# VectorE waits for a count of GpSimd's gathers between its one-hots

## The chip, the cores and the metric

The kernel runs on one core of one Trainium2 chip. The metric is the device time of one execution in microseconds. Five engines share the core: TensorE (PE, matmuls; PEld is its weight load), VectorE (DVE), ScalarE (ACT), GpSimd (POOL) and SyncE (SP). Each runs its own instruction stream in order, and the streams meet at semaphores.

## The reference

A recommendation tower over 512 samples. 26 tables of 1,000 to 125,000 rows with 128 columns are looked up by id; the 26 rows and the dense features of a sample make 27 vectors. All 351 pairwise dot products go, with the dense features, through three dense layers.

```python
e = jnp.stack([tbl_0[ids[:, 0]], tbl_1[ids[:, 1]], ...
], axis=1)                                               # 512 x 26 x 128
combined = jnp.concatenate([dense_features[:, None, :], e], axis=1)
interactions = jnp.einsum('bfd,bgd->bfg', combined, combined)
iu, ju = jnp.triu_indices(27, k=1)
z = jnp.concatenate([dense_features, interactions[:, iu, ju]], axis=1)
h = jnp.concatenate([z, dense_features], axis=1)         # 512 x 607
h = jnp.maximum(h @ W_top1 + b_top1, 0.0)                # 512
h = jnp.maximum(h @ W_top2 + b_top2, 0.0)                # 256
y = h @ W_top3                                           # 512 x 1
```

## The kernel before

**Two ways to look up.** Eleven small tables (1,000 or 1,250 rows) are looked up on PE as a product with one-hot columns. The table is loaded whole by SP in chunks of 128 rows; ACT copies it to `hi` (L344, a rounded copy), DVE takes `lo = raw - hi` (`low_part`, L515), and PE multiplies both with a one-hot matrix of the ids (`lookup`, L710 and L713; `last_lookup`, L730 and L734). DVE makes a one-hot matrix of one chunk for two tables by comparing the ids with row numbers (`one_hots`, L533; `last_one_hots`, L546); ACT makes the last chunk of each group. The tables go in groups: one, two, two, two, and the last four together in two halves of the batch. Eight one-hot buffers are in use, and DVE waits for PE (`onehot_used`) before it writes one again.

The other fifteen tables are gathered by GpSimd: 60 indirect DMAs (L260), each of 128 rows of 512 bytes into one slot of `rows`. `rows` has eight buffers of a unit each; a unit is mostly three gathers, so 24 gathers can be issued before the ninth unit has to wait for PE's transposes of the first (`unit_done`). In this document gather n is the n-th of the 60 in the order of issue. PE transposes each unit (`unit_transpose`, L752), ACT puts it into the feature tile `feat` (L398, L404).

**The rest.** The batch has four tiles of 128. For each, PE makes the dot products as 4 x 64 small matmuls (`gram_products`, L761), DVE turns them (`turn`, L562), ACT and DVE pack the pairs, PE transposes them (L773) and runs the layers (L778, L785, L835, L842).

**The order.** All streams are written out by hand. On POOL: some constants, then the 60 gathers, with no wait but for the index and for free buffers. On DVE: constants and the index (L610), then one-hots and low parts from L623 to L654, then the tiles. On PE: the lookups with the unit transposes between them (L859 to L876), from L881 on the gram products of the first tile between the last lookups. The gram product (0, 0) comes after `unit_transpose(6)` and the first two chunks of the second half of the last group; `unit_transpose(7)` comes after gram product (0, 3). SP loads a table into the ring `raw` once DVE has made the `lo` of the one that lay there (`lo_ready`, L285).

Of the kernel before, what the change touches and what calls it, by code (L numbers as in the profile page):

```python
# [100 lines left out]
    ORDER += members  # L101
assert len(ORDER) == len(set(ORDER)) == PAIRS
LATE = 14


UNITS = []
# [19 lines left out]
def tower(nc, ids_gather, ids_oh, dense, tables, gather_tables, w1_dense, w1_pairs, b1, w2, b2, w3, y):  # L126
    f32, f32r, i32 = mybir.dt.float32, mybir.dt.float32r, mybir.dt.int32
    ALU, ACT = mybir.AluOpType, mybir.ActivationFunctionType
    with ExitStack() as ctx:
# [3 lines left out]
        def sem(name):  # L133
            return ctx.enter_context(nc.semaphore(name))
# [72 lines left out]

        h1a_done, h1b_done, h1a_out, h1b_out = sem("h1a_done"), sem("h1b_done"), sem("h1a_out"), sem("h1b_out")
        h2a_done, h2b_done, h2a_out, h2b_out = sem("h2a_done"), sem("h2b_done"), sem("h2a_out"), sem("h2b_out")
        y_done, y_out, y_stored = sem("y_done"), sem("y_out"), sem("y_stored")  # L210

        def slot_of_all_rows(slot, b0, b1):
# [11 lines left out]
        def pads(t0, t1):  # L224

            return feat[:, t0:t1, :, :, F:FP].rearrange("d t q s f -> d (t q s) f")

        def hi_order(i, k):

            return PIECE_ORDER.index((i, k)) + 1  # L230
# [6 lines left out]
        def all_used(i):  # L237

            return GROUP_START[next(g for g, members in enumerate(GROUPS) if i in members) + 1]
# [3 lines left out]
        @block.gpsimd  # L243
        def _(pool):
            pool.iota(row_no_i[:, 0, 0:7], pattern=[[1, 7]], base=0, channel_multiplier=7).then_inc(row_no_i_ready, 1)
            pool.iota(row_no_i[:, 0, 7:8], pattern=[[1, 1]], base=7 * P, channel_multiplier=1).then_inc(row_no_i_ready, 1)
            pool.memset(ident[:, :], 0.0).then_inc(ident_ready, 1)
            pool.wait_ge(ident_ready, 1)
            pool.affine_select(out=ident[:, :], in_=ident[:, :], compare_op=ALU.not_equal, fill=1.0, base=0,
                               pattern=[[-1, P]], channel_multiplier=1).then_inc(ident_ready, 1)  # L250
            pool.iota(row_no_i[:, 1, 0:9], pattern=[[1, 9]], base=0, channel_multiplier=9).then_inc(row_no_i_ready, 1)
            pool.iota(row_no_i[:, 1, 9:10], pattern=[[1, 1]], base=9 * P, channel_multiplier=1).then_inc(row_no_i_ready, 1)
            pool.memset(pads(0, 1), 0.0).then_inc(pad_ready, 1)
            pool.wait_ge(index_ready, 1)
            for u, (t, r, first, count) in enumerate(UNITS):
                if u >= ROW_BUFS:
                    pool.wait_ge(unit_done, u - ROW_BUFS + 1)
                for m in range(count):
                    n = t * TILE_DMAS + first + m
                    pool.indirect_dma_start(  # L260
                        out=rows[:, u % ROW_BUFS, m, :], out_offset=None, in_=gather_tables,
                        in_offset=bass.IndirectOffsetOnAxis(ap=index[:, n:n + 1], axis=0)
                    ).then_inc(rows_landed[u % ROW_BUFS], 16)

        @block.sync
        def _(sp):
# [58 lines left out]
        def _(act):  # L325
# [82 lines left out]
            def pack_rectangles(starts):  # L408
                for a in starts:
                    n = min(PACK, F - a)  # L410
                    at = PACKED["rectangle", a]
                    step = nc.scalar.activation(packed[:, at:at + n * a].rearrange("p (g f) -> p g f", f=a),
                                                turned[:, a - 1:a - 1 + n, 0:a], ACT.Copy)
                return step

            def pack_tile(t):
                act.wait_ge(turned_ready, 2 * t + 1)
                if t:
                    act.wait_ge(zt_done, t)
                pack_rectangles([a for a in (*STARTS, F - 1) if a >= LATE])  # L420
                act.wait_ge(turned_ready, 2 * t + 2)
                pack_rectangles([a for a in STARTS if a < LATE]).then_inc(packed_a, 1)

# [85 lines left out]
        def _(dve):  # L509
            def low_part(i, k):  # L510
                if k == 0 and BEFORE[i] is not None:
                    dve.wait_ge(onehot_used, all_used(BEFORE[i]))
                dve.wait_ge(hi_ready, hi_order(i, k))
                a, b = RING_AT[i] + PIECES[i][k][0], RING_AT[i] + PIECES[i][k][1]
                nc.vector.tensor_tensor(lo[:, a:b], raw[:, a:b], hi[:, a:b].bitcast(f32),  # L515
                                        ALU.subtract).then_inc(lo_ready, 1)

            def one_hots(g, c0, c1):

                n = len(GROUPS[g])  # L520
                ids = ids_rep[:, g % ID_BUFS, 0:n, :]
                if c0 == 0 and g < 2:
                    dve.wait_ge(ids_rep_ready, (1, SPREAD)[g])
                elif c0 == 0:
                    dve.wait_ge(ids_rep_landed[g], 16)
                if g >= 2:
                    ids = ids.bitcast(i32)
                kind = 0 if CHUNKS[GROUPS[g][0]] == CHUNKS[0] else 1
                for c in range(c0, c1):
                    j = GROUP_START[g] + c  # L530
                    if j >= OH_BUFS:
                        dve.wait_ge(onehot_used, j - OH_BUFS + 1)
                    nc.vector.tensor_scalar(onehot[:, j % OH_BUFS, 0:n, :], ids, row_no[:, kind, c:c + 1], None,  # L533
                                            ALU.is_equal).then_inc(onehot_ready, 1)

            def last_one_hots(half, c0, c1):

                if half == 0 and c0 == 0:
                    dve.wait_ge(ids_rep_landed[len(GROUPS)], 16)
                    dve.wait_ge(ids_rep_landed[len(GROUPS) + 1], 16)  # L540
                first = len(GROUPS) % ID_BUFS
                ids = ids_rep[:, first:first + 2].rearrange("p g i b -> p (g i) b").bitcast(i32)
                for c in range(c0, c1):
                    j = HALF_START[half] + c
                    dve.wait_ge(onehot_used, j - OH_BUFS + 1)
                    nc.vector.tensor_scalar(onehot[:, j % OH_BUFS].rearrange("p i (k b) -> p (i k) b", k=2),  # L546
                                            ids[:, :, half * HALF_B:(half + 1) * HALF_B], row_no[:, 0, c:c + 1], None,
                                            ALU.is_equal).then_inc(onehot_ready, 1)
# [6 lines left out]
            def turn(t):  # L555

                dve.wait_ge(gram_done, (t + 1) * R)
                if t:
                    dve.wait_ge(packed_a, t)
                    dve.wait_ge(packed_v, t)  # L560
                for a, b in ((LATE, F), (1, LATE)):
                    nc.vector.transpose(turned[:, a - 1:b - 1, :], ps_gram_rows[t % 2][:, :, a - 1:b - 1]  # L562
# [21 lines left out]
            def h1_second_half(t):  # L584
                for m in range(M1 // 2, M1):
# [2 lines left out]
                    nc.vector.tensor_scalar(h1[:, m, :], h1_sums[t][m], b1_sb[:, m:m + 1], 0.0,  # L588
                                            ALU.add, ALU.max).then_inc(h1b_out, 1)

            def h2_second_half(t):
                dve.wait_ge(h2b_done, t + 1)
                if t == 0:
                    dve.wait_ge(w23_landed, 48)
                nc.vector.tensor_scalar(h2[:, 1, :], ps_zt[:, 0:P], b2_sb[:, 1:2], 0.0,
                                        ALU.add, ALU.max).then_inc(h2b_out, 1)
# [29 lines left out]
            low_part(0, 1)  # L626
            one_hots(0, 4, 6)
            low_part(0, 2)
            one_hots(0, 6, 8)
            one_hots(1, 0, 1)  # L630
            low_part(1, 0)
            low_part(2, 0)
            one_hots(1, 1, 3)
            low_part(1, 1)
            low_part(2, 1)
            one_hots(1, 3, 9)
            one_hots(2, 0, 2)
            low_part(3, 0)
            one_hots(2, 2, 3)
            low_part(4, 0)  # L640
            one_hots(2, 3, 7)
            one_hots(3, 0, 2)
            low_part(5, 0)
            one_hots(3, 2, 3)
            low_part(6, 0)
            one_hots(3, 3, 7)
            last_one_hots(0, 0, 2)
            low_part(7, 0)
            last_one_hots(0, 2, 3)
            low_part(8, 0)  # L650
            last_one_hots(0, 3, 7)
            low_part(9, 0)
            low_part(10, 0)
            last_one_hots(1, 0, 7)  # L654
            dve.wait_ge(w1_landed, 48)
            nc.vector.tensor_tensor(w1_dense_sb[:, 0, :], w1_dense_sb[:, 0, :], w1_dense_sb[:, 1, :],
                                    ALU.add).then_inc(dense_weights_ready, 1)
# [6 lines left out]
            pack_diagonals(1)  # L664
            h1_second_half(0)
            h2_second_half(0)
            y_evacuate(0)
            zt_evacuate(1)
            h1_second_half(1)
            h2_second_half(1)  # L670
            turn(2)
            pack_diagonals(2)
            y_evacuate(1)
            zt_evacuate(2)
            h1_second_half(2)
            h2_second_half(2)
            y_evacuate(2)
            turn(3)
# [311 lines left out]
```

## Time and profile before

| | |
|---|---|
| runs of the kernel before | 152.6, 154.01, 156.07 us (median 154.01) |
| profiled execution | 154.46 us, span 152.7 us |
| granted TensorE clock, mean over the span | 0.855 |
| busy: PE / PEld / DVE / ACT / POOL | 114.4 / 96.9 / 60.9 / 52.7 / 79.7 us |

The span runs from the first to the last instruction of the profiled execution. Lines of a timeline give the start and the duration of an instruction or of several alike (x7), in us from the span's start, with the engine, the line of the kernel, the operation, what it writes and reads, and in brackets the idle time of the engine just before it with what ended it. Instructions of one engine overlap by some 0.07 us, since the next one begins to read while the last one writes. The end of a gather's row is the end of its descriptors' making on GpSimd; the rows land later.

### The profile page before, as it was taken

How to read it: one execution, taken by the hardware profiler on the slowest of the kernel's cores; microseconds unless marked ns; L12 is line 12 of the kernel's file. 1: busy time of each engine (PE TensorE's matmuls, PEld its weight loads, DVE VectorE, ACT ScalarE, POOL GpSimd, SP SyncE). 2: the span in 40 equal slices, each digit the busy share in tenths (PEclk: the TensorE clock that was granted, in tenths of full speed). 3: DMA queues.
4: the chain of work that ended last, by engine and by line, in shares of the span. 5: the costliest groups of instructions: out<-in, count | busy, mean ns of one | idle time of the engine just before them, and what ended most of it. 6: DMA issues, size and time to landing. Idle time of an engine off the chain costs nothing.

```text
span 152.7 us, 3589 instructions
## 1 busy us (share of the span) xinstructions
PE 114.4 (75%) x1573; PEld 96.9 (64%) x1573; DVE 60.9 (40%) x122; ACT 52.7 (34%) x98; POOL 79.7 (52%) x71
## 2 busy tenths in 40 slices
PE   5998980699999695361112994956898999699694
PEld 4776760578889694341011993935897898697592
DVE  6999997079497494000000040002502214311521
ACT  4765640496696919000000010124132213413310
POOL 6789999788787877777770024065354200000000
PEclk9999999559999999555555599598579999999999
DMA  3899958218997111122220002011121100000000
GB/s 89 288 295 348 356 183 293 55 50 260 348 235 201 41 41 49 54 56 55 56 54 18 4 4 52 4 39 34 34 55 31 26 0 4 4 0 4 4 0 1
DMA packets 8224, 14.22 MB, mean 93 GB/s; under 512 B 2050, under 2 KB 4590, under 8 KB 8209
## 3 DMA queue, kind: packets, MB, share of 16 engines
q1 hardware_dynamic: 6289, 10.07, 21.3%
q0 software_dynamic: 1920, 3.94, 9.6%
q8 instruction: 12, 0.20, 0.5%
q14 instruction: 3, 0.02, 0.1%
HBM read 14.00 MB, written 0.00 MB: 92 GB/s over the span
## 4 chain that ended last, share of the span: by engine, by line
PE 53%; issue 18%; DMA 12%; ACT 9%; POOL 4%; DVE 2%; ACTq 0%
PE ps L761 13%; DMA rows<-in_gather_tables,index 11%; PE ps L785 8%; PE ps L730 6%; PE ps L752 5%; PE ps L734 5%; PE ps L835 5%; POOL rows L260 4%; PE ps L710 3%; PE ps L713 3%; ACT hi L344 3%; PE ps L778 2%; PE ps L773 2%; ACT onehot L379 1%; ACT onehot L377 1%
## 5 line engine op out<-in xcount | busy, mean ns | idle before, releaser
L260 POOL DMA_INDIRECT rows<-in_gather_tables,index x60 | 78.0, 1300 | 39.5 <-PE ps L752 22.7
L761 PE MATMUL ps<-feat 128*32 128x26 f32 x1024 | 21.1, 205 | 23.8 <-issue 21.5
L761 PEld LDWEIGHTS ps<-feat 128*32 128x32 f32 x1024 | 15.9, 121 | 29.9 <-issue 26.0
L404 ACT ACTIVATE feat<-ps 128x384 f32<-128x384 f32 (+2 forms) x17 | 8.5, 504 | 66.0 <-PE ps L752 64.8
L710 PE MATMUL ps<-onehot,hi 128*128 128x512 f32 (+2 forms) x60 | 26.6, 444 | 0.6 <-DVE onehot L533 0.6
L713 PE MATMUL ps<-onehot,lo 128*128 128x512 f32 (+2 forms) x60 | 25.7, 428 | 0.0
L533 DVE TENSOR_SCALAR onehot<-ids_rep,row_no 128x1024 fp32r<-128x1024 int32 (+2 forms) x31 | 19.4, 670 | 6.1 <-issue 5.2
L730 PE MATMUL ps<-onehot,hi 128*128 128x256 f32 (+1 forms) x64 | 19.4, 332 | 1.5 <-ACT onehot L379 1.3
L734 PE MATMUL ps<-onehot,lo 128*128 128x256 f32 (+1 forms) x64 | 17.9, 309 | 0.6 <-issue 0.6
L562 DVE STREAM_TRANSPOSE turned<-ps 128x416 f32<-128x416 f32 x8 | 4.5, 595 | 33.9 <-PE ps L761 33.9
L730 PEld LDWEIGHTS ps<-onehot,hi 128*128 128x128 f32 (+1 forms) x64 | 13.9, 217 | 2.6 <-ACT onehot L379 1.5
L752 PE MATMUL ps<-ident,rows 128*128 128x128 f32 x60 | 11.3, 305 | 5.6 <-DMA rows<-in_gather_tables,index 5.6
L710 PEld LDWEIGHTS ps<-onehot,hi 128*128 128x128 f32 (+2 forms) x60 | 12.9, 215 | 3.9 <-DVE onehot L533 1.0
L515 DVE TENSOR_TENSOR lo<-raw,hi 128x1024 fp32r<-128x1024 f32 (+3 forms) x15 | 14.2, 964 | 1.1 <-issue 1.1
L785 PE MATMUL ps<-pairsT,w_pairs_sb 117*128 117x128 f32 x96 | 14.2, 292 | 0.4 <-DVE pairsT L581 0.4
L713 PEld LDWEIGHTS ps<-onehot,lo 128*128 128x128 f32 (+2 forms) x60 | 12.7, 212 | 2.6
L734 PEld LDWEIGHTS ps<-onehot,lo 128*128 128x128 f32 (+1 forms) x64 | 14.1, 220 | 0.2 <-issue 0.2
L344 ACT ACTIVATE hi<-raw 128x1024 fp32r<-128x1024 f32 (+3 forms) x15 | 12.2, 852 | 4.9 <-DMA raw<-in_tbl 4.9
L785 PEld LDWEIGHTS ps<-pairsT,w_pairs_sb 117*128 117x128 f32 x96 | 12.9, 205 | 0.7 <-DVE pairsT L581 0.6
L752 PEld LDWEIGHTS ps<-ident,rows 128*128 128x128 f32 x60 | 7.3, 151 | 7.3 <-DMA rows<-in_gather_tables,index 6.0
L546 DVE TENSOR_SCALAR onehot<-ids_rep,row_no 128x1024 fp32r<-128x1024 int32 x14 | 9.6, 747 | 4.2 <-issue 4.2
L588 DVE TENSOR_SCALAR h<-ps,b_sb 128x128 f32<-128x128 f32 x8 | 2.5, 347 | 14.4 <-PE ps L785 14.4
(53 smaller groups left out, 95.2 us busy)
## 6 DMA issues: line engine op xcount, KB each, us to landing
raw<-in_tbl SPq DMA_DIRECT2D x8, 448.0 KB
ids_rep<-in_ids_oh SPq DMA_DIRECT2D x4, 512.0 KB, 5.8
rows<-in_gather_tables,index POOLq DMA_INDIRECT x60
w_pairs_sb<-in_w_pairs SPq DMA_DIRECT2D x1, 702.0 KB
raw<-in_tbl SPq DMA_DIRECT2D x2, 320.0 KB
raw<-in_tbl SPq DMA_DIRECT2D x2, 256.0 KB
w_dense_sb<-in_w_dense SPq DMA_DIRECT2D x1, 512.0 KB
w_sb<-in_w SPq DMA_DIRECT2D x1, 512.0 KB
```

The source lines that it names most:

```text
L260: pool.indirect_dma_start(out=rows[:, u % ROW_BUFS, m, :], out_offset=None, in_=gather_tables, in_offset=bass.IndirectOffsetOnAxis(ap=inde ...
L344: nc.scalar.activation(hi[:, at + a:at + b], raw[:, at + a:at + b], ACT.Copy).then_inc(hi_ready, 1)
L515: nc.vector.tensor_tensor(lo[:, a:b], raw[:, a:b], hi[:, a:b].bitcast(f32), ALU.subtract).then_inc(lo_ready, 1)
L533: nc.vector.tensor_scalar(onehot[:, j % OH_BUFS, 0:n, :], ids, row_no[:, kind, c:c + 1], None, ALU.is_equal).then_inc(onehot_ready, 1)
L546: nc.vector.tensor_scalar(onehot[:, j % OH_BUFS].rearrange("p i (k b) -> p (i k) b", k=2), ids[:, :, half * HALF_B:(half + 1) * HALF_B], r ...
L710: nc.tensor.matmul(ps_lookup[g][:, j], hi[0:k, RING_AT[i] + c], matrix, start=(c == 0), stop=False)
L713: last = nc.tensor.matmul(ps_lookup[g][:, j], lo[0:k, RING_AT[i] + c], matrix, start=False, stop=(c == CHUNKS[i] - 1))
L730: nc.tensor.matmul(ps_last[half][j][:, k], hi[0:rows_of, RING_AT[i] + c], matrix, start=(c == 0), stop=False)
L734: last = nc.tensor.matmul(ps_last[half][j][:, k], lo[0:rows_of, RING_AT[i] + c], matrix, start=False, stop=(c == LAST_CHUNKS - 1))
L752: last = nc.tensor.transpose(ps_unit[u % 2][:, m * P:(m + 1) * P], rows[:, u % ROW_BUFS, m, :], ident[:, :])
L761: last = nc.tensor.matmul(ps_gram_rows[t % 2][s * Q:(s + 1) * Q, q, 0:G1], feat[:, t, q, s, :], feat[:, t, q, s, 1:F], start=True, stop=True)
L785: last = nc.tensor.matmul(h1_sums[t][m], w1_pairs_sb[:, c, m * P:(m + 1) * P], pairsT[:, c, :], start=False, stop=(c == PAIR_CHUNKS - 1))
```

## The change

A constant `PACED = 27` and a semaphore `gathers_issued` are new. Behind each of the first 27 gathers GpSimd issues a nop that adds one to the semaphore. DVE gets 25 waits, from 2 to 27 gathers, between its one-hots and low parts; some runs of one-hots are split for that. Nothing else changes, and no instruction of DVE changes its place.

```diff
+PACED = 27
...
+        gathers_issued = sem("gathers_issued")
...
                         in_offset=bass.IndirectOffsetOnAxis(ap=index[:, n:n + 1], axis=0)
                     ).then_inc(rows_landed[u % ROW_BUFS], 16)
+                    if 3 * u + m + 1 <= PACED:
+                        pool.engine_nop().then_inc(gathers_issued, 1)
...
+            def let_gathers_in(n):
+
+                dve.wait_ge(gathers_issued, n)
...
             low_part(0, 2)
+            let_gathers_in(2)
             one_hots(0, 6, 8)
             one_hots(1, 0, 1)
+            let_gathers_in(3)
             low_part(1, 0)
             low_part(2, 0)
+            let_gathers_in(4)
             one_hots(1, 1, 3)
             low_part(1, 1)
+            let_gathers_in(5)
             low_part(2, 1)
-            one_hots(1, 3, 9)
+            let_gathers_in(6)
+            one_hots(1, 3, 6)
+            let_gathers_in(7)
+            one_hots(1, 6, 9)
+            let_gathers_in(9)
             one_hots(2, 0, 2)
+            let_gathers_in(10)
             low_part(3, 0)
+            let_gathers_in(11)
             one_hots(2, 2, 3)
             low_part(4, 0)
-            one_hots(2, 3, 7)
+            let_gathers_in(12)
+            one_hots(2, 3, 5)
+            let_gathers_in(13)
+            one_hots(2, 5, 7)
+            let_gathers_in(14)
             one_hots(3, 0, 2)
+            let_gathers_in(15)
             low_part(5, 0)
+            let_gathers_in(16)
             one_hots(3, 2, 3)
             low_part(6, 0)
-            one_hots(3, 3, 7)
+            let_gathers_in(17)
+            one_hots(3, 3, 5)
+            let_gathers_in(18)
+            one_hots(3, 5, 7)
+            let_gathers_in(19)
             last_one_hots(0, 0, 2)
+            let_gathers_in(20)
             low_part(7, 0)
+            let_gathers_in(21)
             last_one_hots(0, 2, 3)
             low_part(8, 0)
-            last_one_hots(0, 3, 7)
+            let_gathers_in(22)
+            last_one_hots(0, 3, 5)
+            let_gathers_in(23)
+            last_one_hots(0, 5, 7)
+            let_gathers_in(24)
             low_part(9, 0)
+            let_gathers_in(25)
             low_part(10, 0)
-            last_one_hots(1, 0, 7)
+            let_gathers_in(26)
+            last_one_hots(1, 0, 3)
+            let_gathers_in(27)
+            last_one_hots(1, 3, 7)
```

## Rows read from the trace of the kernel before

**Rows 1.** The page: its span, and the chain that ended last, by engine.

```profile
span 152.7 us, 3589 instructions
...
PE 53%; issue 18%; DMA 12%; ACT 9%; POOL 4%; DVE 2%; ACTq 0%
```

**Rows 2.** The waits of PE: total us, times, longest us.

```profile
PE ps L761 <- issue: 21.5, 29, 1.9
PE ps L752 <- DMA rows<-in_gather_tables,index: 5.6, 1, 5.6
```

**Rows 3.** The timeline of POOL up to gather 7 (start us, us, what).

```profile
1.36 0.29 POOL L249 TENSOR_SCALAR_AFFINE_SELECT ident<-ident 128x128 f32<-128x128 f32 x1 [0.16 <-POOL ident L247]
...
1.70 0.13 POOL L252 IOTA row_no_i<- 128x1 int32 x1
...
10.87 15.55 POOL L260 DMA_INDIRECT rows<-in_gather_tables,index  x1 [0.30 <-issue]
26.73 0.95 POOL L260 DMA_INDIRECT rows<-in_gather_tables,index  x1 [0.30 <-issue]
```

**Rows 4.** The timeline of DVE from 10 to 31 us.

```profile
10.37 1.54 DVE L515 TENSOR_TENSOR lo<-raw,hi 128x640 fp32r<-128x640 f32 x2
...
13.17 1.54 DVE L515 TENSOR_TENSOR lo<-raw,hi 128x640 fp32r<-128x640 f32 x2
14.64 5.38 DVE L533 TENSOR_SCALAR onehot<-ids_rep,row_no 128x1024 fp32r<-128x1024 f32 x8
...
21.74 1.20 DVE L515 TENSOR_TENSOR lo<-raw,hi 128x1024 fp32r<-128x1024 f32 x1
22.88 2.72 DVE L533 TENSOR_SCALAR onehot<-ids_rep,row_no 128x1024 fp32r<-128x1024 int32 x4
30.78 0.75 DVE L533 TENSOR_SCALAR onehot<-ids_rep,row_no 128x1024 fp32r<-128x1024 int32 x1 [5.18 <-issue]
```

**Rows 5.** The timeline of PE: after its first stand, and at its return to speed.

```profile
28.06 0.90 PE L752 MATMUL ps<-ident,rows 128*128 128x128 f32 x3 [5.60 <-DMA rows<-in_gather_tables,index]
...
83.72 0.86 PE L761 MATMUL ps<-feat 128*32 128x26 f32 x45 [0.44 <-issue]
```

**Rows 6.** The timeline of POOL: gathers 18, 23, 25, 27, 28, 45 and 46.

```profile
42.73 1.50 POOL L260 DMA_INDIRECT rows<-in_gather_tables,index  x1 [0.30 <-issue]
...
50.23 1.96 POOL L260 DMA_INDIRECT rows<-in_gather_tables,index  x1 [0.30 <-issue]
...
53.75 1.42 POOL L260 DMA_INDIRECT rows<-in_gather_tables,index  x1 [0.30 <-issue]
...
56.80 1.03 POOL L260 DMA_INDIRECT rows<-in_gather_tables,index  x1 [0.30 <-issue]
58.13 1.02 POOL L260 DMA_INDIRECT rows<-in_gather_tables,index  x1 [0.30 <-issue]
...
79.47 0.94 POOL L260 DMA_INDIRECT rows<-in_gather_tables,index  x1 [0.30 <-issue]
90.55 0.95 POOL L260 DMA_INDIRECT rows<-in_gather_tables,index  x1 [10.14 <-PE ps L752]
```

**Rows 7.** Busy time by stretch: length, PE, PEld, DVE, ACT, POOL, clock, DMA, GB/s.

```profile
65.00:84.00 19.00, 5.28 (x45) 3.34 (x48) 0.00 (x0) 0.00 (x0) 11.75 (x13) 0.50 0.18 46
84.00:90.00 6.00, 6.00 (x188) 5.49 (x181) 0.15 (x1) 0.00 (x0) 0.00 (x0) 0.64 0.02 5
90.00:95.00 5.00, 3.01 (x76) 2.34 (x74) 1.45 (x6) 0.53 (x1) 2.84 (x3) 1.00 0.15 38
95.00:100.00 5.00, 5.00 (x125) 4.58 (x123) 0.00 (x0) 1.28 (x7) 0.94 (x1) 0.66 0.02 5
```

**Rows 8.** The timeline of DVE from 42 to 59 us.

```profile
42.19 1.22 DVE L515 TENSOR_TENSOR lo<-raw,hi 128x1024 fp32r<-128x1024 f32 x1
...
48.99 2.39 DVE L515 TENSOR_TENSOR lo<-raw,hi 128x1024 fp32r<-128x1024 f32 x2 [1.12 <-issue]
...
53.60 4.74 DVE L546 TENSOR_SCALAR onehot<-ids_rep,row_no 128x1024 fp32r<-128x1024 int32 x7 [2.23 <-issue]
```

## The prediction

> **What bounds the kernel now.** I read the page's span and chain first, then PE's waits, then the timelines of POOL, DVE and PE side by side, and last the busy time by stretch.
>
> The chain is half PE, and 18% of it is "issue", time in which PE waits for nothing that the profile shows [rows 1]. Among PE's waits that is 21.5 us at the gram products (L761); the next is one wait of 5.6 us for gathered rows [rows 2]. So there are two places to understand.
>
> The first is the sixth gather. A free gather takes 0.95 us; the sixth starts at 10.87 and takes 15.55, so it ends at 26.42 [rows 3]. During all of it DVE works without a pause, from before 10.87 on to 22.88 + 2.72 = 25.60 [rows 4]. The gather ends 0.82 us after DVE falls idle. PE, which needs it for the second unit's transposes, stands from 22.46 until 28.06 [rows 5].
>
> The second is the stretch from 58 to 84 us. POOL issues gathers 28 to 45, at 58.13 to 79.47, one each 1.25 us, and then has to wait for the transposes of the eighth unit: its next one is at 90.55 [rows 6]. From 65 to 84, PE runs 45 matmuls in 19 us; from 84 to 90, with no gather, 188 in 6 us [rows 7]. The pattern returns: 76 matmuls in 90 to 95 with three gathers, 125 in 95 to 100 with one [rows 7]. PE takes up speed at 83.72 [rows 5], 3.3 us after gather 45 ends (79.47 + 0.94 = 80.41). I do not know why gathers starve PE, only that the rows say so. What follows 83.72 is a chain of PE, ACT and DVE with the last 15 gathers triggered by PE itself, and it should move as a block. So the end of the kernel hangs on the end of gather 45, and that on the end of gather 27, 56.80 + 1.03 = 57.83, since the 18 gathers between need only their 1.25 us each [rows 6] and buffers that PE has freed by then.
>
> My sum is therefore: time = 154.46 (the profiled execution: span 152.7 and 1.76 around it) + (new end of gather 27 − 57.83). The median of the runs, 154.01, is 0.3% from that.
>
> **How gathers and DVE hold each other.** A gather that starts inside a DVE instruction ends 0.82 us after that instruction does. Gather 18 ends at 42.73 + 1.50 = 44.23, and the lo subtraction ended at 42.19 + 1.22 = 43.41; gather 23 ends at 52.19, the second subtraction at 51.38 [rows 6, 8]. It slips in between one-hots that run back to back: in the seven from 53.60 to 58.34, three gathers (25 to 27) ran, the first in 1.42, the last in 1.03 us [rows 6, 8]. DVE is not slowed by them: those seven have a pitch of (4.74 − 0.75) / 6 = 0.665 us, one alone takes 0.75 [rows 4, 8]. Only gather 6 was never let in.
>
> Here a rule speaks against the rows. The Trainium skill (SBUF — State Buffer, section Who interferes with whom) says that a tensor_tensor takes only the read side of the port pair that DVE shares with GpSimd, and infers that it does not hold up descriptor generation. The trace disagrees: gathers 18 and 23 waited for subtractions, to the hundredth. By the rule each of the five lone subtractions below would cost about 0.9 us less, and the time would be some 4.6 us lower.
>
> **The change part by part.** Up to the wait for gather 6 DVE's order and times stay: gathers 2 to 5 end before DVE asks for them. DVE ends the second pair of subtractions at 13.17 + 1.54 = 14.71 [rows 4] and now waits. Gather 6, held until then, ends at 14.71 + 0.82 = 15.53. That takes away 10.89 us. Its rows landed 1.6 us after its end before (28.06), so PE, which asks at about 22.5, need not stand for them; what is late next is DVE itself.
>
> From here DVE and POOL run in step, 20 steps for 21 gathers. Two costs are unknown.
> - From a gather's end to DVE's next start, through the new nop and a semaphore. The nearest row is POOL's own wait on its memset, 0.16 us; bounds are 0 and the 0.30 that POOL takes between two gathers [rows 3]. I take 0.16.
> - The nop on POOL's own path: between 0 and 0.13, a small iota [rows 3]. I take 0, since the next gather is held by DVE anyway. If DVE restarts later than POOL, that cover is gone and it costs up to 21 × 0.13 = 2.7 us.
>
> DVE restarts 0.16 after a gather ends, the next gather starts after 0.30, so it always falls into DVE's first instruction. A step that begins with a one-hot takes 0.16 + 0.75 + 0.82 = 1.73 us; a lone subtraction 0.16 + 1.22 + 0.82 = 2.20. There are 5 lone subtractions (11.0 us) and 11 steps of 1.73 (19.0). Behind each of the three groups of one-hot and subtraction, DVE does not wait and the gather falls into the next group: 1.80 each by the same rule (5.4). The step with two gathers (8 and 9) takes 2.66, since gather 8 starts in the last one-hot of the group before and gather 9 in the second of its own. Sum 38.1, so gather 27 ends at 15.5 + 38.1 = 53.6, and 57.83 − 53.6 = **4.2 us are gained**. By the bounds of the handover, 20 × 0.16 = 3.2 less or 20 × 0.14 = 2.8 more: 50.4 to 56.4.
>
> Behind DVE's waits stand its own one-hots and subtractions, for which PE waits, and SP's loads of tables 7 to 10. The fourth long subtraction is done at about 25.9 rather than 21.74 + 1.20 = 22.94 [rows 4], so PE will idle some 3.4 us there; but it stood until 28.06 before, so it is still earlier. DVE's last one-hot comes at about 57 instead of 53.60 + 4.74 = 58.34 [rows 8]. Thus the first gram product begins about when it did, and gather 45 alone sets the gain: 154.46 − 4.2 = **150.3 us**.
>
> **The rivals.**
> - *Held through the whole group (slower).* What happened to gather 6 happens in each step: the gather gets in only when DVE stops. Then a step costs 0.16 + group + 0.82. The groups between gathers 6 and 27 are three of three one-hots (2.08 each), nine of two (1.41), three of one-hot and subtraction (1.88) and five subtractions: 30.7 us. So 30.7 + 20 × 0.98 + 1.25 for the second gather of one step = 51.6, gather 27 ends at 67.1, and the time is 154.46 + 9.3 = **163.8**. For it: gather 6 over 14.7 us [rows 3, 4]. Against: gathers 25 to 27 [rows 6, 8]. A held step costs what its group has beyond the first instruction, 0.89 us on average over the 15 groups with more than one; 5 such steps eat the gain. The Trainium skill (the same section) states this rule: the port pair is an exclusive lock for the whole instruction and the other side blocks fully. The trace shows it within single instructions, and over a run of them once.
> - *The waits hardly bite (much faster).* The handover takes over 0.30, the next gather starts on an idle DVE and runs its 0.95 [rows 3] beside the group. A cycle of 1.25 is shorter than nearly every group, and gather 27 ends with DVE's own work: 15.5 + 0.2 + 30.7 = 46.4, gain 11.4, **143.0**. Against it: the 0.16.
> - *PE's starvation is not the gathers' doing (same).* Then only DVE's 1 to 2 us at the last one-hots count: **153**. Against: rows 7, read above.
> - *The count runs ahead of the descriptors (same).* If the nop passes while a gather is held, the waits are open early, gather 6 stays stuck, and the time is 154 to 155. No row shows a nop.
>
> **How the numbers follow.** Chances: my sum 0.50, with its own range 147 to 153 (the two ends of the handover); hardly biting 0.17; held through 0.17; the two same cases 0.16 together. Two per cent of 154.46 is 3.1 us, about what a measurement of this kernel can tell from no change: 151.4 and 157.5. Of my sum 0.38 lies under 151.4 and 0.12 within. Faster 0.38 + 0.17 = 0.55, same 0.12 + 0.16 = 0.28, slower 0.17. The range reaches from the hardly biting case, 142, to 157, which takes in a handful of held steps beyond the break-even; the fully held case (0.13 or so) and a little below 142 are left out.
>
> **What would show it.** Right: the sixth gather ends near 15.5; gathers 7 to 27 come each 1.7 to 2.2 us and the 27th ends at 50 to 56; PE speeds up some 3 us after gather 45. Wrong: gathers after 6 that end 0.82 after the last instruction of a group (held through), gathers each 1.25 us while DVE works (hardly biting), a nop's count ahead of its gather, or a PE that crawls with no gather in flight, or runs freely beside them.

## The result and the profile after

The changed kernel takes 143.48 us (median; 141.08 to 145.15) beside 154.12 us before (152.6 to 156.07). The ratio is 0.928, with a 95% interval from 0.922 to 0.935: it is faster by 7.2%, some 10.6 us. The forecast was 150.3, in a range from 142 to 157. The profiled execution takes 143.06 us with a span of 141.2. Ratios with an interval use undisturbed runs alone; the profiled executions of e1, e5, e8 and e9 were slower ones, so their total times are not compared.

Lines have moved: gathers are L263, the new nop L268, the subtractions L520, the one-hots L538 and L551, the lookups L749 and L752, the last lookups L769 and L773, the unit transposes L791, the gram products L800.

The page of the changed kernel, its span and its chain (before: [rows 1]), and the waits of PE that answer to [rows 2]:

```profile
span 141.2 us, 3634 instructions
...
PE 58%; POOL 13%; another core or an unknown queue 10%; issue 9%; ACT 5%; DVE 3%; POOLq 0%; ACTq 0%; DVEq 0%
```

```profile
PE ps L769 <- ACT onehot L384: 7.7, 1, 7.7
PE ps L800 <- issue: 5.7, 13, 0.5
```

The wait for gathered rows (5.6 us) is gone, and the 21.5 us of "issue" at the gram products have become 5.7. New is one wait of 7.7 us for a one-hot of ACT.

The timeline of POOL in the changed kernel: gathers 3, 6, 7, 10, 11, 13, 14, 17, 27, 28, 36, 37 and 46 (before: [rows 3, 6]).

```profile
6.32 4.70 POOL L263 DMA_INDIRECT rows<-in_gather_tables,index  x1 [0.30 <-issue]
...
14.67 1.10 POOL L263 DMA_INDIRECT rows<-in_gather_tables,index  x1 [0.30 <-issue]
16.07 1.33 POOL L263 DMA_INDIRECT rows<-in_gather_tables,index  x1 [0.30 <-issue]
...
20.36 1.33 POOL L263 DMA_INDIRECT rows<-in_gather_tables,index  x1 [0.31 <-issue]
22.00 1.80 POOL L263 DMA_INDIRECT rows<-in_gather_tables,index  x1 [0.30 <-issue]
...
25.74 0.94 POOL L263 DMA_INDIRECT rows<-in_gather_tables,index  x1 [0.30 <-issue]
26.99 1.01 POOL L263 DMA_INDIRECT rows<-in_gather_tables,index  x1 [0.30 <-issue]
...
30.97 0.94 POOL L263 DMA_INDIRECT rows<-in_gather_tables,index  x1 [0.30 <-issue]
...
44.48 0.94 POOL L263 DMA_INDIRECT rows<-in_gather_tables,index  x1 [0.30 <-issue]
45.73 0.94 POOL L263 DMA_INDIRECT rows<-in_gather_tables,index  x1 [0.30 <-issue]
...
56.30 0.94 POOL L263 DMA_INDIRECT rows<-in_gather_tables,index  x1 [0.30 <-issue]
57.94 0.94 POOL L263 DMA_INDIRECT rows<-in_gather_tables,index  x1 [0.70 <-remote]
...
81.10 0.94 POOL L263 DMA_INDIRECT rows<-in_gather_tables,index  x1 [7.48 <-PE ps L791]
```

The sixth gather ends at 14.67 + 1.10 = 15.77 instead of 26.42. Gather 3 is now the one that sticks, 4.70 us, until DVE pauses. Gather 27 ends at 44.48 + 0.94 = 45.42 instead of 57.83, which is 12.4 us earlier. Gather 46 starts at 81.10 instead of 90.55, only 9.45 us earlier, and the kernel ends 11.4 us earlier. So some 3 us are lost between gathers 27 and 46, and 2 come back behind them.

The timeline of DVE in the changed kernel (before: [rows 4, 8]):

```profile
11.09 1.56 DVE L520 TENSOR_TENSOR lo<-raw,hi 128x640 fp32r<-128x640 f32 x2 [0.89 <-POOLq L268]
...
20.12 1.42 DVE L538 TENSOR_SCALAR onehot<-ids_rep,row_no 128x1024 fp32r<-128x1024 int32 x2 [0.22 <-issue]
21.75 1.23 DVE L520 TENSOR_TENSOR lo<-raw,hi 128x1024 fp32r<-128x1024 f32 x1 [0.22 <-issue]
...
24.54 1.22 DVE L520 TENSOR_TENSOR lo<-raw,hi 128x1024 fp32r<-128x1024 f32 x1
25.67 4.18 DVE L538 TENSOR_SCALAR onehot<-ids_rep,row_no 128x1024 fp32r<-128x1024 int32 x6
...
37.19 0.86 DVE L551 TENSOR_SCALAR onehot<-ids_rep,row_no 128x1024 fp32r<-128x1024 int32 x1 [1.05 <-PE ps L752]
```

DVE waits for the count only up to about 24 us. The six one-hots from 25.67 on run without a pause although two waits stand between them. From 37 us on DVE waits for PE.

Last the rows that show where the 3 us go: PE's transposes of the fifth unit, ACT's copy of them, PE's wait for ACT's one-hot, and the busy time from 46 to 58 us (columns as in [rows 7]).

```profile
41.03 0.49 PE L791 MATMUL ps<-ident,rows 128*128 128x128 f32 x3
```

```profile
57.70 0.52 ACT L409 ACTIVATE feat<-ps 128x384 f32<-128x384 f32 x1 [14.26 <-remote]
```

```profile
62.28 0.58 PE L769 MATMUL ps<-onehot,hi 104*128 104x256 f32 x1 [7.71 <-ACT onehot L384]
```

```profile
46.00:58.00 12.00, 4.32 (x13) 3.16 (x12) 2.26 (x3) 0.29 (x1) 8.86 (x10) 0.51 0.20 51
```

PE's records of the transposes end at 41.52, and ACT is let on to them at 57.70. In the 12 us from 46 PE runs 13 matmuls. Up to 54.57 that is the crawl of [rows 7] (45 in 19 us), now at the beginning of the row of gathers rather than at its end; from there to 62.28 PE stands for ACT's one-hot, which ACT makes only after the late copy of the fifth unit. So the new wait of 7.7 us is a consequence of that late copy. ACT is let on when GpSimd stops: gather 36 ends at 57.24, and gather 37 needs the buffer of that fifth unit.

### The profile page after: what moved, and what is told of

Its sections match the earlier page's. It is cut to its first block, busy times and chain, and to the rows that moved or that the text cites. A ratio compares the mean times of both kernels' runs of the same rounds, so it can differ in the third digit from the quotient of the medians.

```text
span 141.2 us, 3634 instructions
## 1 busy us (share of the span) xinstructions
PE 110.0 (78%) x1573; PEld 92.6 (66%) x1573; DVE 61.9 (44%) x122; ACT 52.7 (37%) x98; POOL 68.7 (49%) x71
## 4 chain that ended last, share of the span: by engine, by line
PE 58%; POOL 13%; another core or an unknown queue 10%; issue 9%; ACT 5%; DVE 3%; POOLq 0%; ACTq 0%; DVEq 0%
POOL rows L263 13%; PE ps L800 11%; PE ps L824 9%; PE ps L791 6%; PE ps L769 6%; PE ps L752 5%; PE ps L874 5%; PE ps L773 5%; PE ps L749 5%; PE ps L817 2%; PE ps L812 2%; ACT hi L349 1%; PE ps L881 1%; ACT feat L409 1%
## 5 line engine op out<-in xcount | busy, mean ns | idle before, releaser
L263 POOL DMA_INDIRECT rows<-in_gather_tables,index x60 | 67.0, 1116 | 39.1 <-PE ps L791 22.6
L769 PE MATMUL ps<-onehot,hi 128*128 128x256 f32 (+1 forms) x64 | 20.5, 344 | 11.5 <-ACT onehot L384 7.7
L749 PE MATMUL ps<-onehot,hi 128*128 128x512 f32 (+2 forms) x60 | 24.9, 414 | 1.3 <-DVE onehot L538 1.3
L752 PE MATMUL ps<-onehot,lo 128*128 128x512 f32 (+2 forms) x60 | 24.3, 405 | 1.4 <-DVE lo L520 1.4
L769 PEld LDWEIGHTS ps<-onehot,hi 128*128 128x128 f32 (+1 forms) x64 | 14.5, 227 | 13.6 <-ACT onehot L384 8.5
L800 PE MATMUL ps<-feat 128*32 128x26 f32 x1024 | 16.5, 197 | 8.1 <-issue 5.7
L773 PE MATMUL ps<-onehot,lo 128*128 128x256 f32 (+1 forms) x64 | 19.1, 322 | 3.0 <-issue 3.0
L800 PEld LDWEIGHTS ps<-feat 128*32 128x32 f32 x1024 | 12.9, 113 | 12.3 <-issue 7.9
L538 DVE TENSOR_SCALAR onehot<-ids_rep,row_no 128x1024 fp32r<-128x1024 int32 (+2 forms) x31 | 19.4, 676 | 1.4 <-POOLq L268 0.9
L520 DVE TENSOR_TENSOR lo<-raw,hi 128x1024 fp32r<-128x1024 f32 (+3 forms) x15 | 14.3, 969 | 8.3 <-issue 7.4
L773 PEld LDWEIGHTS ps<-onehot,lo 128*128 128x128 f32 (+1 forms) x64 | 14.6, 229 | 3.0 <-issue 3.0
L551 DVE TENSOR_SCALAR onehot<-ids_rep,row_no 128x1024 fp32r<-128x1024 int32 x14 | 10.3, 761 | 12.8 <-remote 7.2
L752 PEld LDWEIGHTS ps<-onehot,lo 128*128 128x128 f32 (+2 forms) x60 | 11.7, 194 | 4.9 <-DVE lo L520 2.7
L749 PEld LDWEIGHTS ps<-onehot,hi 128*128 128x128 f32 (+2 forms) x60 | 11.7, 195 | 4.3 <-DVE onehot L538 2.1
L349 ACT ACTIVATE hi<-raw 128x1024 fp32r<-128x1024 f32 (+3 forms) x15 | 12.4, 853 | 5.1 <-DMA raw<-in_tbl 5.0
L791 PE MATMUL ps<-ident,rows 128*128 128x128 f32 x60 | 10.9, 296 | 0.0
L791 PEld LDWEIGHTS ps<-ident,rows 128*128 128x128 f32 x60 | 7.2, 148 | 1.4 <-issue 0.5
```

What stands on the lines that cost most here:

```text
L263: pool.indirect_dma_start(out=rows[:, u % ROW_BUFS, m, :], out_offset=None, in_=gather_tables, in_offset=bass.IndirectOffsetOnAxis(ap=inde ...
L349: nc.scalar.activation(hi[:, at + a:at + b], raw[:, at + a:at + b], ACT.Copy).then_inc(hi_ready, 1)
L749: nc.tensor.matmul(ps_lookup[g][:, j], hi[0:k, RING_AT[i] + c], matrix, start=(c == 0), stop=False)
L752: last = nc.tensor.matmul(ps_lookup[g][:, j], lo[0:k, RING_AT[i] + c], matrix, start=False, stop=(c == CHUNKS[i] - 1))
L769: nc.tensor.matmul(ps_last[half][j][:, k], hi[0:rows_of, RING_AT[i] + c], matrix, start=(c == 0), stop=False)
L773: last = nc.tensor.matmul(ps_last[half][j][:, k], lo[0:rows_of, RING_AT[i] + c], matrix, start=False, stop=(c == LAST_CHUNKS - 1))
```

## The experiments

**Which of the waits bring the gain?** e1 keeps only the waits of before gather 7, e2 only those from gather 7 on, e3 none, though the nops stay. e7 keeps the single wait for gather 6.

```diff
 e1: let_gathers_in(2) ... let_gathers_in(6) stay
-            let_gathers_in(7) ... let_gathers_in(27)
 e2: let_gathers_in(7) ... let_gathers_in(27) stay
-            let_gathers_in(2) ... let_gathers_in(6)
 e3:
-            let_gathers_in(2) ... let_gathers_in(27)
 e7: let_gathers_in(6) stays
-            let_gathers_in(2) ... let_gathers_in(5)
-            let_gathers_in(7) ... let_gathers_in(27)
```

> The changed kernel with DVE's waits for gathers 2 to 6 alone; the 20 waits for 7 to 27 are taken out, the nops stay. Theory A (the whole gain is that one stuck gather is let in early; the later waits neither help nor cost): the sixth gather ends at about 15.5 us, gathers 7 to 27 then take about the 31.1 us that they took before (26.73 to 57.83), so gather 27 ends near 47 and the time is 143 to 146 us. Theory B (without the later waits a gather sticks again, as one did in the changed kernel at gather 3): one gather of some us among 7 to 27, and 147 to 154 us.

> The changed kernel with the 20 waits for gathers 7 to 27 alone; the five for 2 to 6 are taken out. Theory A: the stuck gather is let in at the first wait that is left, behind the first three one-hots of the second group, at about 17.5 us instead of 15.5, and up to gather 27 DVE and the gathers go in step as in the changed kernel: about 2 us more than it, 144 to 147 us. Theory B (each of the early waits counts, since a gather can stick at any of the first six and those behind it are then late too): gather 7 is due only after several more gathers, so DVE stands at its first wait for each gather that is missing, 1.25 us each, up to 149 us.

> The nops and the semaphore without any of DVE's waits. If the gain comes from the waits, this is the kernel before: a gather sticks until DVE's first pause at about 25.6 us and the time is 153 to 156 us. If it came from the nops (the gathers' start times shifted by 0.03 us each), no gather sticks and it is 143 to 147 us.

> The changed kernel with one of DVE's 25 waits: that for six gathers, ahead of the fourth one-hot of the second group. Theory A (all of the gain is that DVE pauses once, early enough for the stuck gather): the sixth gather ends 0.82 us after 14.7, at 15.5, and the time is that of the run with the waits 2 to 6, 142 to 146 us. Theory B (the waits for 2 to 5 are needed as well, because another gather than the sixth can stick): a gather among the first five ends late, the wait for six then stands for several gathers at 1.25 us each, and the time is 146 to 150 us.

| | median us | ratio to before | gather 6 ends | gather 27 ends |
|---|---|---|---|---|
| before | 154.12 | | 26.4 | 57.8 |
| changed | 143.48 | 0.922 to 0.935 | 15.8 | 45.4 |
| e1, waits up to 6 | 143.73 | 0.917 to 0.935 | 15.5 | 46.2 |
| e7, one wait | 145.37 (143.65 to 145.59) | | 15.4 | 46.1 |
| e2, waits from 7 | 147.9 | 0.945 to 0.963 | 17.5 | 47.9 |
| e3, no wait | 156.5 (154.28 to 158.01) | | 26.4 | 57.0 |

The timeline of POOL, gather 6, in e7, then in e2, then in e3:

```profile
10.76 4.66 POOL L263 DMA_INDIRECT rows<-in_gather_tables,index  x1 [0.30 <-issue]
```

```profile
10.82 6.65 POOL L263 DMA_INDIRECT rows<-in_gather_tables,index  x1 [0.30 <-issue]
```

```profile
10.81 15.55 POOL L263 DMA_INDIRECT rows<-in_gather_tables,index  x1 [0.30 <-issue]
```

The nops do nothing: e3 has the 15.55 us of [rows 3] to the hundredth, and its 156.5 us stand beside 155.67 of the kernel before on the same chip. One pause of DVE at the right place brings the end of gather 27 from 57 to 46. The twenty waits behind it take at most one more microsecond off that end and move the time by nothing that these runs can tell: e1's interval covers that of the changed kernel. Nor do they cost anything. For e7 there is no interval, since of the seven runs of the kernel before beside it one took 147.82 us and six 153.64 to 155.77 (the same holds for e8, e9 and e10); whether its 145.37 is worse than e1's 143.73 is not shown. In e2 DVE pauses two us later and the time is some 4 us longer.

**What slows PE while gathers run?** [rows 7] and the 13 matmuls above show the two together, not which causes which. e12 leaves gathers 28 to 45 out (PE's counts of landed rows are cut to match), e13 puts plain loads of the same size in their place, e8 (with e7's one wait) holds them until PE has transposed seven units.

```diff
 e12:
+                    if 9 <= u <= 14:
+                        continue
 e13, for gathers 28 to 45:
-                    pool.indirect_dma_start(out=rows[:, u % ROW_BUFS, m, :], ...)
+                    pool.dma_start(rows[:, u % ROW_BUFS, m, :], gather_tables[g * P:(g + 1) * P, :])
 e8:
-                    pool.wait_ge(unit_done, u - ROW_BUFS + 1)
+                    pool.wait_ge(unit_done, max(u - ROW_BUFS + 1, 7 if u > ROW_BUFS else 0))
```

> Leaves out gathers 28 to 45 altogether; the transposes of those units take what lies in the buffers, so only time is read. All waits are kept. Theory A (TensorE and its signals are slowed by the row of gathers that GpSimd issues): up to gather 27, at about 45.4 us, as in the changed kernel; from 46 us on TensorE issues over 60 matmuls in 4 us (13, 9, 8 and 4 in the changed kernel's crawl), ScalarE empties unit 5 before 50 us (57.7), and unit 8 is transposed before 65 us (81.1). Theory B (TensorE is slowed there by something else: its half clock, its one-hots, the loads of the tables): the crawl stays up to 55 us or later, and unit 5 comes after 54.

> Gathers 28 to 45 become plain loads of 128 rows of a table that lie in a row, issued by GpSimd into the same buffers with the same waits; the values are not those of the ids, so only time is read. Theory A (what slows TensorE goes with the indirect form: its descriptors, made on GpSimd one by one): GpSimd's loads take well under the 0.95 us of a gather each, and TensorE is free from 46 us on: over 60 matmuls in 4 us, unit 5 emptied before 50 us. Theory B (what slows it is the rows that land, or any transfer that GpSimd starts): 18 loads of the same 64 KB move as much, as early or earlier; the crawl stays up to 54 us or later.

> One wait, and gathers from the 28th on are held until PE has made the seventh unit's transposes; after that GpSimd waits as before. Theory P (PE crawls because gathers run): between 42 and 52 us, without gathers, PE keeps its speed; the seventh unit's transposes come at 50 to 54 us instead of 69, and the crawl begins only there, with 18 gathers in a row up to about 75 us. The time is then about that of the changed kernel, 138 to 145 us, since the crawl is moved and not taken away. If PE's crawl at 42 us comes from something else (the end of the table loads, the last group's lookups), it stays where it was, the gathers come behind it, and the time is 155 us or more.

e12 takes 130.75 us, e13 129.34 (one run each). Busy time by stretch in e12, then in e13:

```profile
46.00:58.00 12.00, 10.23 (x66) 9.18 (x65) 8.68 (x12) 7.01 (x10) 0.00 (x0) 0.78 0.03 8
58.00:64.00 6.00, 6.00 (x262) 5.36 (x263) 1.00 (x2) 3.03 (x5) 0.00 (x0) 1.00 0.01 3
```

```profile
46.00:58.00 12.00, 10.07 (x71) 9.36 (x71) 9.19 (x13) 7.41 (x11) 9.37 (x16) 0.92 0.30 90
58.00:64.00 6.00, 6.00 (x251) 5.36 (x250) 1.12 (x2) 3.16 (x5) 1.70 (x3) 1.00 0.16 36
```

ACT's copy of the fifth unit in e12, and GpSimd's first twelve plain loads in e13:

```profile
47.43 0.52 ACT L411 ACTIVATE feat<-ps 128x384 f32<-128x384 f32 x1 [1.85 <-remote]
```

```profile
45.86 7.35 POOL L265 DMA_DIRECT2D rows<-in_gather_tables  x12
```

Gather 27 ends at 45.42 us in the changed kernel, at 45.60 in e12 and at 45.84 in e13. Without the row of gathers behind it PE runs 66 matmuls where it ran 13, and unit 8 is transposed at 64.6 in e12 and 64.7 in e13; in the changed kernel at 80.6. The tables, the one-hots and their loads are the same in e12, so it is these eighteen gathers that cost the 16 us. ACT gets the fifth unit at 47.43, 10.3 us earlier than in the changed kernel. One number of the expectation was missed: over 60 matmuls in 4 us come from 56 us on (95 from 56 to 60 in e12). Before that PE runs lookups, of which 36 fill the 4 us from 54 to 58, and stands 1.07 us for ACT's one-hot, which is done at 51.96 in e12. e13 says that it isn't the transfer of 64 KB either: the plain loads come every 0.61 us, twice as dense as gathers, the core moves 90 GB/s from 46 to 58 us instead of 51, and PE is free beside them.

A row of gathers alone does not make the crawl, though. The kernel before in a stretch with gathers, then e7 in two stretches with four gathers each:

```profile
48.00:56.00 8.00, 6.73 (x56) 6.53 (x56) 4.79 (x6) 5.41 (x6) 6.48 (x6) 1.00 0.25 67
```

```profile
48.00:52.00 4.00, 4.00 (x21) 4.00 (x20) 0.00 (x0) 0.00 (x0) 3.08 (x4) 0.50 0.25 69
60.00:64.00 4.00, 1.55 (x4) 0.97 (x4) 0.03 (x1) 0.00 (x0) 2.89 (x4) 0.50 0.17 49
```

In e7 PE works without a pause from 48 to 52, beside gathers each 1.25 us; in the same row, from 60 to 64, it runs 4 matmuls. The granted clock is 0.50 (1.2 GHz) in both, so the clock is not what tells them apart. From 46 to 58 e7 has 41 matmuls and e1 39, with all their gathers, and e7 copies the fifth unit at 42.46. So the 13 matmuls and the late fifth unit are one execution's share of the crawl; what every profile with the full row shows is the late unit 8 (80.6 in the changed kernel, 81.5 in e1 and in e7). Why PE slows only from some gather of the row on, no run tells.

e8 took 151.93 to 157.0 us. It holds the gathers back and then lets them go in one row from 59.06 to 81.97. Its busy time by stretch:

```profile
64.00:84.00 20.00, 3.98 (x40) 2.67 (x36) 0.00 (x0) 0.00 (x0) 13.70 (x15) 0.57 0.19 52
84.00:92.00 8.00, 7.04 (x158) 6.25 (x158) 0.74 (x2) 0.27 (x1) 0.04 (x1) 0.59 0.01 2
```

The crawl has moved with the row, as expected. The time was not as expected: 138 to 145 us were forecast, and it is back where the kernel before was. The row is now one of 18 gathers without a break, and the seventh unit, before which it cannot start, was transposed at 58.3 instead of 50 to 54. Gather 27 ended as early as in e7. An early gather 27 alone is worth nothing if the row behind it stands in PE's way.

**Can the row be broken up?** e4 and e5 put a fill behind each gather from the 28th on, of 128x400 and 128x64 numbers; e6 lets GpSimd run three units less ahead of PE from the tenth unit on; e9 (with e7's one wait) two units less, e10 (the same) three less for the tenth to the thirteenth unit alone; e11 is e4 and e6 together.

```diff
 e4 (SPARE = 400), e5 (SPARE = 64):
+                    g = 3 * u + m + 1 - (u == NU - 1)
+                    if g >= SPACED_FROM:
+                        if g > SPACED_FROM:
+                            pool.wait_ge(spaced, g - SPACED_FROM)
+                        pool.memset(spare[:, :], 0.0).then_inc(spaced, 1)
 e6 (AHEAD = 3; e9 has 2; e10 has 3, only for u <= ROW_BUFS + 4):
-                    pool.wait_ge(unit_done, u - ROW_BUFS + 1)
+                    pool.wait_ge(unit_done, u - ROW_BUFS + 1 + AHEAD * (u > ROW_BUFS))
```

> The changed kernel with a fill of a spare tile of 128x400 on GpSimd behind each gather from the 28th on; nobody reads that tile. The fill is estimated at 0.5 us from the 0.74 us of a fill of 128x640, so these gathers come each 1.7 to 1.9 us instead of 1.25. Theory P (PE crawls when gathers follow each other at 1.25 us; in the changed kernel the crawl begins at 42 to 43 us, just when DVE no longer holds the gathers up): PE keeps its speed from 44 us on, ACT's stand of 14 us for the fifth unit's transposes goes, and the time falls by 8 to 15 us, to 129 to 135 us. Theory Q (PE crawls whenever gathers are in flight, at whatever pace): the crawl lasts until the buffers are full as before, which is now 9 x 0.5 = 4.5 us later, and the time rises by 2 to 5 us, to 146 to 149 us.

> The same with a fill of 128x64, estimated at 0.15 to 0.3 us with its wait, so that gathers from the 28th on come each 1.4 to 1.5 us. Theory P with a sharp bound at 1.25 us: as good as the fill of 400, 129 to 135 us. Theory P with a gradual bound: between it and the changed kernel, 135 to 142 us. Theory Q: 144 to 146 us.

> The changed kernel, in which the gathers of a unit from the tenth unit on (gather 28) wait for the transposes of the unit five before instead of eight before, so that POOL can run three units less ahead and stops earlier. Theory P and Q alike hold that the crawl ends when gathers stop: gathers 28 to 36 no longer run in one row while PE is in the last lookups, POOL stops after one unit at a time, and the crawl of 42 to 58 us shrinks to a few us at each unit: 130 to 138 us. If the crawl has nothing to do with gathers, it stays, and gathers that start later add to it: 143 to 150 us.

> One wait, and from the tenth unit on GpSimd may run six units ahead of PE's transposes instead of eight. Theory P: the crawl is cut as with five units ahead, and PE has more rows in hand in the second half: 135 to 140 us, better than with five. If the number of units ahead does not matter for the crawl: 142 to 146 us as with one wait alone.

> One wait, and GpSimd runs five units ahead for the units 10 to 13 only, and eight ahead again behind them. Theory P: the crawl at 42 to 58 us is cut as in the run with five units ahead throughout (eighth unit's transposes at about 69 us instead of 80.6), and the second half is not short of rows as there: 130 to 138 us. If a crawl comes back once the eight units ahead are allowed again (about nine gathers in a row), 138 to 144 us.

> The two changes that each took some us off the changed kernel, together: all waits, a fill of 128x400 on GpSimd behind each gather from the 28th on, and GpSimd three units less ahead of TensorE from the tenth unit on. Theory A (both take effect by breaking the rows of gathers, so the second finds little left to gain): 138 to 141.5 us, no faster than the better of the two (140.7 and 141.4) by more than 2 us. Theory B (they work at different places and add): the first took 2.8 us off, the second 2.1 to 4.6, so 136 to 138.5 us. Theory C (together they starve TensorE of rows in the second half, where the last gathers are then late): 143 us or more.

| | median us | ratio to before | unit 8 transposed at (start of its last transpose) |
|---|---|---|---|
| changed | 143.48 | 0.922 to 0.935 | 80.6 |
| e5, fill of 64 | 145.52 | 0.921 to 0.936 | 82.0 |
| e4, fill of 400 | 140.69 | 0.893 to 0.907 | 79.8 |
| e6, three units less | 141.4 | 0.905 to 0.919 | 68.7 |
| e9, two units less | 145.38 (140.52 to 147.14) | | 76.6 |
| e10, three less at first | 144.85 (140.96 to 147.17) | | 66.1 |
| e11, e4 and e6 | 135.05 (133.84 to 136.22) | 0.874 to 0.890 | 68.0 |

Busy time by stretch in e4, in e6 and in e11:

```profile
46.00:58.00 12.00, 6.06 (x20) 4.33 (x19) 4.99 (x5) 5.44 (x6) 10.91 (x14) 0.50 0.15 39
```

```profile
46.00:58.00 12.00, 10.34 (x64) 9.34 (x65) 8.44 (x12) 7.27 (x11) 7.55 (x7) 0.77 0.14 36
```

```profile
46.00:58.00 12.00, 9.64 (x54) 9.01 (x53) 8.93 (x10) 6.15 (x8) 9.92 (x12) 0.72 0.15 40
```

A fill of 64 is too small: gathers come each 1.27 to 1.28 us where nothing holds them, and unit 8 is as late as in the changed kernel (82.0 beside 80.6). A fill of 400 makes it 1.55 to 2.0 us and takes 2.85% off. In its profile units 6 and 7 are transposed 5.5 us earlier than in the changed kernel (57.84 and 63.42 instead of 63.30 and 69.09), but the row then runs on to gather 45 (75.38), PE pauses beside it between its gram products up to 75.8, 0.3 to 0.5 us each time, and the lead is 0.8 us at the transposes of unit 8, 1.6 at those of unit 9 and 2.0 at the last. That the fill caused the early lead is not shown: e1 and e7, without a fill, have unit 6 at 48 us. The 140.69 lies between what the two theories had asked for, so neither held as it stood. Three units less ahead end the crawl before unit 8 (64 matmuls; 66 without gathers), and unit 8 comes 11.9 us earlier. Of that 4.6 us are left at the last transposes. PE waits for no gathered rows meanwhile; its "issue" time at the gram products is 10.5 us instead of 5.7. The forecasts of e6 (130 to 138 us), e9 (135 to 140) and e10 (130 to 138, or up to 144) were all too low, the last by under a microsecond. e10 shows the other side of the same thing; its busy time by stretch:

```profile
56.00:68.00 12.00, 10.49 (x345) 9.23 (x344) 3.34 (x9) 4.57 (x8) 4.58 (x5) 1.00 0.08 22
68.00:80.00 12.00, 4.63 (x39) 3.33 (x39) 0.00 (x0) 0.00 (x0) 9.26 (x10) 0.63 0.21 56
```

With the lead cut for four units only, PE runs 345 matmuls in 12 us; then gathers 37 to 48 have all their buffers free, run in one row from 66.69 to 81.35, and PE crawls beside them. e9's profile was one in which gather 3 stuck for 8.97 us; it says nothing on the lead.

Together, in e11, the two add within what the runs can tell: the fill had taken 2.85% of the time before off the changed kernel, the shorter lead 1.6%, and 0.928 − 0.029 − 0.016 = 0.883 against 0.882 measured, each ratio with an interval of some 0.007 to either side. It is the fastest kernel here that does all the work, 12% under the kernel before, with an interval below that of the changed kernel. It stands 4 to 6 us above e12 and e13, in which eighteen gathers are left out or replaced.

## Why the prediction was right, and where it was wrong

**Right: the sixth gather, in the changed kernel by luck.** Forecast to end at 15.53, it ended at 15.77, and PE's stand of 5.6 us [rows 5] is gone. But the way there was another: DVE was to meet gathers 2 to 5 without waiting, and it waited 0.89 us for gather 3. That one stuck, and the same 0.82 us after DVE's pause it was through (DVE paused at 8.68 + 1.53 = 10.21, the gather ended at 6.32 + 4.70 = 11.02); gather 6 then started inside DVE's second pair of subtractions and took 1.10. The case that was forecast is that of e1, where the sixth gather ends at 10.87 + 4.66 = 15.53, to the hundredth:

```profile
10.87 4.66 POOL L263 DMA_INDIRECT rows<-in_gather_tables,index  x1 [0.30 <-issue]
```

That one pause of DVE lets this gather in is confirmed by e7, and that the nops do not by e3. That it is gather 6 is not a law.

**The prices were right, the count of them was wrong.** Handover: 0.07 us (gather 6 ends at 15.77, DVE starts at 15.84), inside the bounds of 0 to 0.30, not the 0.16 taken. Nop: nothing, as taken; between two gathers there are still 0.30 us. A held one-hot step was forecast at 1.73 and measured 1.64 (0.07 + 0.75 + 0.82; gather 10 to 11), a held lone subtraction 2.20 against 2.10 (gather 11 to 12).

**Wrong: "it always falls into DVE's first instruction", 20 steps in step.** This is the step that failed, and the reason why the gain was put at 4.2 us, while gather 27 ended 12.4 us earlier. The term was 38.1 us from gather 6 to gather 27 and measured 45.42 − 15.77 = 29.65, or 1.41 a gather. Of the 8.4 us the handover explains 20 × 0.09 = 1.8. The other 6.6 are steps in which the gather was not held for a whole instruction: from start to start, 16 of the 21 took 1.25 to 1.56 us. Gather 13 shows how the step is left. It starts at 25.74, when the subtraction is about to end (24.54 + 1.22 = 25.76) and the next one-hot has begun (25.67), and runs its bare 0.94; it is through before DVE asks for it, so DVE does not wait, and the next gathers meet the seams between one-hots. From 37 us on DVE waited for PE and was idle for much of the time. The forecast had read exactly these seams in [rows 6, 8], for gathers 25 to 27, and then did not let the lockstep break at the first of them.

**The rival that came true, for another reason.** "The waits hardly bite" gave 46.4 for gather 27 and 143.0; measured 45.42 and 143.06 in the profiled execution. Its condition, a handover over 0.30, did not hold. The waits do not bite because the gathers get through by themselves once the first stuck one is out: in e1 and e7, with no wait behind the sixth gather, gather 27 ends at 46.2 and 46.1. It should have had that second condition, and then more than 0.17.

**Right in the sum, not in the way: "the end hangs on the end of gather 45".** With the measured end of gather 27 the sum gives 154.46 + (45.42 − 57.83) = 142.05, 1.0 us from the profiled 143.06. Two errors cancel in that. PE did not speed up behind gather 45, which now ends at 73.61, but at about 64, when the first row of gathers had been broken by full buffers. In the kernel before, PE had transposed seven units when the crawl began, so all gathers up to the 45th had buffers; in the changed kernel only four units had been handed on, so GpSimd stopped at gather 37. So the prediction's condition of "buffers that PE has freed by then" did not hold for the 18 gathers. What the early crawl cost, 3 us up to gather 46, came back as 2 us behind it.

**"PE's starvation is not the gathers' doing"** is refuted by e12 and e13. But "gathers starve PE" was too wide as well: beside gathers 21 to 26 of the trace before PE ran 56 matmuls in 8 us, as the row of 48 to 56 us above shows. "Held through the whole group" came nowhere: no gather after the sixth was held longer than 0.82 us behind the instruction in which it started. Nor did the count run ahead of its gathers: DVE's waits opened 0.07 us behind the gather's end each time.

The rule of the Trainium skill that the prediction weighed (SBUF — State Buffer, Who interferes with whom: a tensor_tensor is inferred not to hold up descriptor generation) disagrees with this trace again. Gather 11 started at 22.00 inside the subtraction of 21.75 to 22.98 and ended at 23.80, 0.82 us behind it.

**Open.** Why one gather sticks over a whole run of instructions, for 15.55 us, when others get in at the first seam, and why it is sometimes the third and sometimes the sixth, no run tells. Nor do they show which part of an indirect gather slows PE, why it begins at another gather of the row in each execution, and by what the spacing of e4 gains its 2.85%.

## What to carry to other kernels

Before lining up two engines step by step, stop one of them once, at the place of the longest held instruction: the five waits of e1 gave all that 25 gave, and the single wait of e7 brought gather 27 to 46.1 instead of 45.4 us. Where a queue of gathers is issued ahead, its length is a quantity to tune: a row that runs as far as the buffers reach can stand in PE's way until it ends, and bounding the lead and spacing the gathers were worth more here (from 0.928 to 0.882 of the time before, some 7 us) than anything else behind the first pause. A sum of steps in lockstep must say what happens at the first step that one side passes without waiting.

## What the runs showed of the hardware

In this kernel a row of gathers each 1.25 us can slow PE to a crawl, and plain loads each 0.61 us do not: unit 8 is transposed at 80.6 us behind the gathers, at 64.7 behind plain loads and at 64.6 with nothing in their place. It is not so all along a row: 21 matmuls in 4 us and later 4 in 4 us beside the same gathers in e7, both at a granted clock of 0.50. What comes out of PE is late with it: three transposes recorded to 41.52 let ACT on at 57.70, 0.46 us after the row's last gather ended.

The Trainium skill (SBUF — State Buffer, Who interferes with whom) states that PE and ACT never wait on anyone. It speaks of the ports of SBUF, and no run here shows whether these are the path; but that PE does not care what GpSimd issues can't be read from it, as the 80.6 against 64.6 us show.

DVE is let on by a nop of GpSimd behind a gather 0.07 us after that gather ends, and the nop adds nothing to the 0.30 us between two gathers.
